# A state-space block on eight cores: the state at a core's first token by matmuls over tokens instead of a longer scan

**Profile.** How to read it: one execution, slowest core, us unless ns; L and a number is a source line. 1 busy time by engine, 2 the same in 40 slices (tenths; PEclk the granted TensorE clock), 3 DMA queues, 4 the chain that set the end, 5 groups by cost and what they waited for, 6 DMA issues and landing times. The chain is left out here.

```text
span 744.3 us, 6202 instructions; the slowest of 8 cores (740.4 to 744.3 us)
## 1 busy us (share of the span) xinstructions
PE 485.4 (65%) x1652; PEld 310.4 (42%) x1652; DVE 653.4 (88%) x1355; ACT 305.8 (41%) x488; POOL 430.6 (58%) x297
## 2 busy tenths in 40 slices
PE   0297999954377844687777479877498886842004
PEld 0175777711256632465533334433343443442003
DVE  5899755429999999999999999999999997759997
ACT  2321322246555644556554555554344452132002
POOL 0847234004977878678778677778678881029200
PEclk9998999965578865588767687877578886856556
DMA  8995222011226542163445176677445440000001
GB/s 251 341 260 186 85 83 83 4 36 29 51 61 119 104 89 40 27 126 109 99 125 123 43 185 175 186 161 211 99 89 124 127 100 0 1 0 0 0 1 56
DMA packets 25396, 74.24 MB, mean 100 GB/s; under 512 B 4034, under 2 KB 4418, under 8 KB 24274
## 3 DMA queue, kind: packets, MB, share of 16 engines
q1 hardware_dynamic: 25362, 73.85, 38.8%
HBM read 72.76 MB, written 1.08 MB: 99 GB/s over the span
## 5 line engine op out<-in xcount | busy, mean ns | idle before, releaser
L709 POOL TENSOR_TENSOR vy<-u_sb,bbc 128x512 f32<-128x512 f32 x256 | 343.3, 1354 | 145.4 <-DVE hring L862 93.5
L862 DVE TENSOR_TENSOR_SCAN hring<-bank,vy 128x512 f32<-128x512 f32 x256 | 304.6, 1215 | 8.7 <-issue 6.2
L598 ACT ACTIVATE bank<-dt_sb,alog 128x512 f32<-128x512 f32 x256 | 176.2, 691 | 208.7 <-DVE hring L862 205.2
L406 PE MATMUL bank<-idn,hring 128*128 128x128 f32 x512 | 96.4, 349 | 126.5 <-DVE hring L862 115.8
L406 PEld LDWEIGHTS bank<-idn,hring 128*128 128x128 f32 x512 | 75.5, 176 | 175.3 <-DVE hring L862 162.0
L343 PE MATMUL bank<-hT_part,w_parts 128*128 128x512 f32 x384 | 101.3, 421 | 13.2 <-POOL hT_part L693 10.9
L343 PEld LDWEIGHTS bank<-hT_part,w_parts 128*128 128x128 f32 x384 | 75.4, 198 | 36.3 <-POOL hT_part L693 12.4
L874 DVE SCALAR_TENSOR_TENSOR vy<-bank,ccm,vy 128x512 f32<-128x512 f32 x120 | 87.9, 732 | 0.2
L442 PE MATMUL bank<-wring,ccb 128*128 128x512 f32 x128 | 77.3, 756 | 3.2 <-issue 3.2
L686 POOL TENSOR_TENSOR w_parts<-wring,w_parts 128x1024 fp32r<-128x1024 f32 x16 | 42.9, 2687 | 56.1 <-DVE w_parts L779 36.4
L456 PE MATMUL bank<-wring,z_sb 128*128 128x512 f32 x128 | 72.6, 725 | 1.2 <-DVE z_sb L896 1.2
(11 more groups left out here) (141 smaller groups left out, 501.2 us busy)
## 6 DMA issues: line engine op xcount, KB each, us to landing
wring<-in_w_in SPq DMA_DIRECT2D x32, 512.0 KB, 3.9
bbc<-b_rows SPq DMA_DIRECT2D x64, 256.0 KB, 5.9
wring<-in_w_mod SPq DMA_DIRECT2D x32, 512.0 KB, 4.1
dt_sb<-in_w_mod_cols SPq DMA_DIRECT2D x8, 1024.0 KB, 12.6
wring<-in_w_out SPq DMA_DIRECT2D x16, 512.0 KB, 3.8
vy<-in_x SPq DMA_DIRECT2D x4, 512.0 KB, 8.6
u_sb<-in_x SPq DMA_DIRECT2D x1, 1024.0 KB, 10.2
out_y<-dt_sb SPq DMA_DIRECT2D x2, 512.0 KB, 3.1
```

The lines of the kernel that those rows point to most:

```text
L406: mm = pe.transpose(ps[4 + tt][:, j * P:(j + 1) * P], hring[:, (GK * step + j) % HR, M0 + tt * P:M0 + (tt + 1) * P], idn[:])
L598: act.activation(ps[6 + i % 2][:], dt_sb[:, kt, :], ACT.Exp, scale=alog[:, kt, n:n + 1]).then_inc(s["da_ready"], 1)
L709: pool.tensor_tensor(vslot(i), u_sb[:, kt % UR], bbc[:, step % BR], ALU.mult).then_inc(s["v_ready"], 1)
L862: dve.tensor_tensor_scan(hring[:, i % HR], ps[6 + i % 2][:], vslot(i), 0.0, ALU.mult, ALU.add).then_inc(s["scan_done"], 1)
```

**Timings so far.**

| what | before |
| --- | --- |
| median of 3 runs | 745.09 us (744.44 to 745.75) |
| the profiled execution's own time | 746.04 us |
| span of its slowest core | 744.3 us |
| VectorE busy | 653.4 us, 88% |
| TensorE busy (matmul) | 485.4 us, 65% |
| GpSimd busy | 430.6 us, 58% |
| ScalarE busy | 305.8 us, 41% |

**Task.**

```
mod = silu(c) @ wmod -> sa, ca, ga, sb, cb, gb          # six rows of 1024 per sequence
h   = layernorm(x) * (1 + ca) + sa
xi, z = split(h @ in_proj)                              # 2 x 2048 channels
xc  = silu(causal_conv4(xi))
dt_r, B, C = rmsnorm each of (xc @ x_proj)              # 64, 16, 16
dt  = softplus(dt_r @ dt_proj + dt_bias)
s[t, d, n] = exp(dt[t, d] * A[d, n]) * s[t-1, d, n] + dt[t, d] * B[t, n] * xc[t, d]      # A = -exp(A_log)
y[t, d] = sum_n s[t, d, n] * C[t, n] + D[d] * xc[t, d]
x   = x + ga * ((y * silu(z)) @ out_proj)
x   = x + gb * ffn(layernorm(x) * (1 + cb) + sb)        # 4 streams, 50 Sinkhorn rounds
```

**Modification.** The scans cover only a core's own 256 tokens and start from a state h0. That state is computed with tokens on partitions: the suffix sum S of dt after each prefix token (one reversed scan per channel tile), exp(-rate * S) for four states and two channel tiles at a time, weighted with u = dt * xc of the prefix, and contracted with B over the tokens. The exponents come from a product of S with a matrix that has the (exponentiated) rates on a diagonal, 64 channels at a time. 64 such units (16 quads of states and channel groups, 2 pairs of tiles, 2 token tiles) are spread over the steps up to step 47; the first six come ahead of the steps. GpSimd makes v for a step in one instruction of 4x256. The modulation rows use four column tiles of 32 and one summing product. In the first stage, the first weight splits and modulation columns are issued in another order, and silu(c) for the columns is held in PSUM (c_ps) instead of SBUF.

```diff
-HR, VR, UR, BR, WR = 6, 4, 8, 4, 5
+QN = 4
+QUADS = NG * N // QN
+UNITS = 4 * QUADS
+KR = P // 2
+HR, VR, UR, BR, WR, ER, AR = 8, 2, 8, 4, 5, 2, 2
...
+def units_by(step):
+    if step < -1:
+        return QN
+    return EARLY_UNITS if step < 0 else min(UNITS, 8 + 56 * step // 47)
...
+            def exponents(k):
+                quad, g, q, half, tt = unit_place(k)
+                if k % 4 == 0:
+                    pe.wait_ge(s["a_ready"], quad + 1)
+                pe.wait_ge(s["s_done"], GK * g + 2 * half + 2)
+                pair_free()
+                for j in range(2):
+                    kt = GK * g + 2 * half + j
+                    for r in range(2):
+                        rows_ = slice(r * KR, (r + 1) * KR)
+                        mm = pe.matmul(ps[r][:, j * TM:(j + 1) * TM], suffix(kt)[rows_, tt * P:(tt + 1) * P],
+                                       rates_of(quad)[rows_, 2 * half + j], start=True, stop=True)
+                mm.then_inc(s["x_mm"], 1)
+                in_pair.append((s["e_ready"], k + 1))
+
+            def contract(k):
+                quad, g, q, half, tt = unit_place(k)
+                pe.wait_ge(s["w_ready"], k + 1)
+                if k % 4 == 0 and quad:
+                    pe.wait_ge(s["c_ev"], quad)
+                for j in range(2):
+                    lo = 32 * (2 * half + j)
+                    mm = pe.matmul(ps[2][lo:lo + 32, :], ccm[:, tt, :], weighted(k)[:, j], start=(tt == 0), stop=(tt == 1))
+                mm.then_inc(s["c_mm"], 1)
+
+            def pick_h0(quad):
+                q = quad % (N // QN)
+                pe.wait_ge(s["c_ev"], quad + 1)
+                pair_free()
+                for i in range(QN):
+                    n = QN * q + i
+                    mm = pe.matmul(ps[0][:, i * GK:(i + 1) * GK], h0_rows[:, i * P:(i + 1) * P], idn[:, n::32],
+                                   start=True, stop=True)
+                mm.then_inc(s["h0_mm"], 1)
+                in_pair.append((s["h0_ready"], quad + 1))
...
-                for kt in dt_units(step):
-                    dt_product(kt)
                 if g and n == 0:
                     turn_y(g - 1)
                 turn_h(step)
-                for kt in z_units(step):
-                    project_z(kt)
-                for i in mod_units(step):
-                    mod_rows(i)
+                units = prefix_units(step)
+                for k in units[:1]:
+                    exponents(k)
+                for k in prefix_units(step - 1):
+                    contract(k)
+                for quad in full_quads(step - 2):
+                    if quad:
+                        pick_h0(quad)
+                for kt, half in z_halves(step):
+                    project_z(kt, half)
+                for kt in dt_units(step):
+                    dt_product(kt)
...
+                for m in part_units(step):
+                    mod_part(m)
+                for m in sum_units(step):
+                    mod_sum(m)
+                for k in units[1:]:
+                    exponents(k)
...
-                    k = q * (KH // QUARTERS) + a
-                    mm = pe.matmul(ps[2 + m % 2][:], ccb[:, k, :], wslot(W_MOD + i)[:, a * 512:(a + 1) * 512], start=(k == 0), stop=(k == KH - 1))
+                    for i in range(QUARTERS):
+                        k = i * (KH // QUARTERS) + a
+                        mm = pe.matmul(ps[0][32 * i:32 * i + 32, :], ccb[:, k, :], wslot(W_MOD + QUARTERS * m + i)[:, a * 512:(a + 1) * 512],
+                                       start=(a == 0), stop=(a == KH // QUARTERS - 1))
...
+            def exponentials(k):
+                act.wait_ge(s["x_mm"], k + 1)
+                if k >= ER:
+                    act.wait_ge(s["c_mm"], k - ER + 1)
+                act.activation(ering[:, k % ER].rearrange("p (c r j) -> p r c j", r=2, j=KR),
+                               x_pair[:].rearrange("p r (c j) -> p r c j", j=KR), ACT.Exp, scale=-1.0).then_inc(s["e_ready"], 1)
...
-                if i >= 2:
-                    act.wait_ge(s["scan_done"], i - 1)
-                act.activation(ps[6 + i % 2][:], dt_sb[:, kt, :], ACT.Exp, scale=alog[:, kt, n:n + 1]).then_inc(s["da_ready"], 1)
+                if step:
+                    act.wait_ge(s["scan_done"], GK * (step - 1) + 2 * half + 2)
+                for j in range(2):
+                    kt = GK * g + 2 * half + j
+                    if n == 0:
+                        act.wait_ge(s["dt_done"], kt + 1)
+                    ins = act.activation(ps[6 + half][:, j * TM:(j + 1) * TM], dt_sb[:, kt, M0:T], ACT.Exp, scale=alog[:, kt, n:n + 1])
+                ins.then_inc(s["da_ready"], 1)
...
+            def weigh(k):
+                quad, g, q, half, tt = unit_place(k)
+                lo = GK * g + 2 * half
+                pool.wait_ge(s["e_ready"], k + 1)
+                u = dt_sb[:, lo:lo + 2, tt * P:(tt + 1) * P].rearrange("p j (o d) -> p j o d", o=1).to_broadcast([P, 2, QN, P])
+                pool.tensor_tensor(weighted(k), weighted(k), u, ALU.mult).then_inc(s["w_ready"], 1)
+
+            def make_v(step):
                 g, n = divmod(step, N)
...
-                    if i >= VR:
-                        pool.wait_ge(s["scan_done"], i - VR + 1)
-                    pool.tensor_tensor(vslot(i), u_sb[:, kt % UR], bbc[:, step % BR], ALU.mult).then_inc(s["v_ready"], 1)
+                if step >= VR:
+                    pool.wait_ge(s["scan_done"], GK * (step - VR + 1))
+                lo = GK * g % UR
+                b = bbc[:, step % BR].rearrange("p (o t) -> p o t", o=1).to_broadcast([P, GK, TM])
+                pool.tensor_tensor(vslot(step), u_sb[:, lo:lo + GK], b, ALU.mult).then_inc(s["v_ready"], 1)
...
+            for step in range(1, STEPS):
+                make_v(step)
+                for k in prefix_units(step - 2):
+                    weigh(k)
...
-                    own.mark(dve.scalar_tensor_tensor(junk, modw[k % 4][:, i], 0.5, c_bc, ALU.mult, ALU.mult, accum_out=modc[:, i, k:k + 1]))
+                own.mark(dve.scalar_tensor_tensor(junk, modw[k % 4][:, i], 0.5, c_ps, ALU.mult, ALU.mult, accum_out=modc[:, i, k:k + 1]))
...
+            def suffix_sums(kt):
+                dve.wait_ge(s["dt_done"], kt + 1)
+                if kt >= 2:
+                    dve.wait_ge(s["u_turned"], kt - 1)
+                dve.tensor_tensor(u_pre[:, kt % 2], dt_sb[:, kt, 0:M0], xc_sb[:, kt, 0:M0], ALU.mult).then_inc(s["upre_done"], 1)
+                dve.wait_ge(s["upre_done"], kt + 1)
+                own.mark(dve.memset(xc_sb[:, kt, M0 - 1:M0], 0.0))
+                dve.tensor_tensor_scan(xc_sb[:, kt, M0 - 2::-1], ones[:, 0:1].to_broadcast([P, M0 - 1]), dt_sb[:, kt, M0 - 1:0:-1], 0.0, ALU.mult, ALU.add
+                                       ).then_inc(s["s_done"], 1)
...
-                dve.tensor_tensor(u_sb[:, kt % UR], dt_sb[:, kt], xc_sb[:, kt], ALU.mult).then_inc(s["u_done"], 1)
-
-            def reset_state(kt):
-
-                dve.wait_ge(s["u_done"], kt + 1)
-                ts(dt_sb[:, kt, M0:M0 + 1], dt_sb[:, kt, M0:M0 + 1], flags[:, 1:2], None, ALU.add).then_inc(s["dt_ready"], 1)
+                dve.tensor_tensor(u_sb[:, kt % UR], dt_sb[:, kt, M0:T], xc_sb[:, kt, M0:T], ALU.mult).then_inc(s["u_done"], 1)
...
-                dve.tensor_tensor_scan(hring[:, i % HR], ps[6 + i % 2][:], vslot(i), 0.0, ALU.mult, ALU.add).then_inc(s["scan_done"], 1)
+                bank, half = 6 + j // 2, j % 2
+                dve.tensor_tensor_scan(hring[:, i % HR], ps[bank][:, half * TM:(half + 1) * TM], vslot(step)[:, j], h0[:, step // QN, n % QN, j:j + 1],
+                                       ALU.mult, ALU.add).then_inc(s["scan_done"], 1)
```

More of the change, by code:

```diff
@@ L48 @@
 W_ALL = W_OUT + KD
-DT_GAP = 3
-DT_LAG = 2
+Z_FIRST = 4
+EARLY_UNITS = 6
+MOD_STEP = 31
 GATE_STEP = 1
@@ L74, in link, with prefix_units, unit_place, full_quads @@
         self.eng.wait_ge(self.sem, self.n)
[L77 to L98, removed]
+def units_by(step):
+    if step < -1:
+        return QN
+    return EARLY_UNITS if step < 0 else min(UNITS, 8 + 56 * step // 47)
+def prefix_units(step):
+    return range(units_by(step - 1), units_by(step))
+def unit_place(k):
+    quad, i = divmod(k, 4)
+    g, q = divmod(quad, N // QN)
+    pair, tt = divmod(i, 2)
+    return quad, g, q, pair, tt
+def full_quads(step):
+    return [k // 4 for k in prefix_units(step) if k % 4 == 3]
+def z_halves(step):
+    halves = []
+    for kt in range(Z_FIRST, KD):
+        first = 1 + 12 * (kt - Z_FIRST) // 5
+        if first <= step <= first + 1:
+            halves.append((kt, step - first))
+    return halves
+def dt_step(kt):
+    c = kt - GK
+    return 2 * c if c < GK else 3 * c - 3
+def dt_units(step, lag=0):
+    return [kt for kt in range(GK, KD) if dt_step(kt) + lag == step]
+def u_units(step):
+    units = []
+    for kt in range(GK, KD):
+        g = kt // GK
+        free = N * (g - 1) + 1 + kt % GK if g >= 2 else 0
```

(127 more changed lines are left out.)

328 lines of the change are left out of this document (203 added, 125 removed).

**Predicted.** It took VectorE to set the pace before and no engine alone in the first 48 steps after; 363 us of steps plus 12 us, 375 for about 421 us, and 5 to 10 us saved earlier gave 690 us, range 650 to 735 us.

**Effect.** Slower: a run takes 8.6% more time than it did.

The changed kernel takes 809.98 us (median of four executions) against 745.28 us for the kernel before: a ratio of 1.0859, 95% interval 1.0834 to 1.0884, 65 us slower. The profiled execution took 809.31 us; its slowest core has a span of 807.3 us, against 744.3 us before.

A forecast was written before the change was run, and what follows sets the result against it.

The forecast's parts named there:

- VectorE then needs about 5.2 us a step: In the 64 scan steps, VectorE's time per step after shorter scans and the added smaller work: about 5.2 us.
- the 145 us expected: VectorE's scans over 256 instead of 512 elements, about 0.65 us each: 256 x 0.565 = 145 us less.
- prefix products, suffix sums and smaller products give back some 10 us: On VectorE in the scan steps, this added work takes back some 10 us of what shorter scans save.
- no engine is alone; I take 6 us for 48 steps: First 48 scan steps: no single engine sets the pace, with prefix work on the other engines; 6 us a step.
- plus 12 us for the first prefix units: Ahead of the first scan: the first prefix units add 12 us to the scan stage.
- 4.7 us forecast: Last 16 scan steps: 4.7 us a step.
- 345 us: GpSimd's v and weighting of 64 blocks: about 6 us a step in the first 48, 345 us in all.
- 145 us forecast: TensorE's 256 products of 256 columns and 128 of 512: 289 us serially, 145 us if pairs on separate strips overlap.
- The strongest way to the other side: Small products do not overlap; TensorE, in order through four engines' handshakes, needs 8.5 us a step: about 805 us; slower: 0.13.
- about 421 us: Scan stage of the kernel before, taken as about 421 us, to be replaced by 375 us.
- the 6.3 us that they start from: VectorE's scan step in the kernel before: four scans of 1.215 us and two sums of 0.732 us, 6.3 us.
- 5 to 10 us: First stage: modulation columns reading PSUM may save 5 to 10 us.

**Why the prediction was wrong.**

The kernel became 65 us slower (809.98 against 745.28 us), outside the range of 650 to 735 us.

**The main cause, as far as it is shown.** The start states are computed in 64 prefix units, each a piece of work that crosses TensorE, ScalarE and GpSimd, and 58 of them are spread over the first 48 steps. The units after the first four cost 79 us: with only those four computed the kernel took 730.3 us (one execution), and the first 48 steps 331.7 us instead of 412.2 us. The second cost is that VectorE is held while GpSimd reads SBUF: with GpSimd's wide products replaced by constant fills of the same tiles the kernel took 759.3 us with fills of 1.9 us and 777.8 us with fills of 2.9 us, where the products take 2.5 us. So this is worth 32 to 50 us. With neither it took 679.0 us (one execution), 66 us less than before: this is what the change earns with its shorter scans, and the two costs together are larger.

**Step that failed: "VectorE then needs about 5.2 us a step".** VectorE was busy 315 us in the first 48 steps, 6.6 us each. Its scans came out near the estimate (0.734 us of record each, 181.4 us together, where 0.65 us was estimated), and 123 us of the 145 us expected did leave VectorE. But "prefix products, suffix sums and smaller products give back some 10 us" was mis-sized. A product with both inputs in SBUF takes 0.42 us alone, and 2.47 us where a GpSimd product of 2.90 us was under way. The six groups of small products and scans that prepare dt and u took 130 us, and 57 us once GpSimd only wrote; the kernel before had 52 us in the four groups that did this. So the 10 us would have been enough but for the holding, 73 us, which the prediction put at nothing. It took GpSimd's doubled width for free, because GpSimd's sum stayed the same. It overlooked that the width is how long VectorE can be made to wait. With each GpSimd product cut in four the kernel took 792.6 us, and the six groups 77 us. The Trainium skill says the same on its page "SBUF — State Buffer", section "Who interferes with whom": a VectorE instruction with two SBUF inputs contends with a GpSimd instruction that reads SBUF, and not with one that only writes it. The trace agrees, by the 0.42 us under fills and the 2.47 us under a product.

The kernel before already showed the holding. The first of its four products per channel tile has a mean of 1.204 us and a median of 1.51 us, where the next three, of the same size, take 0.67 us:

```profile
L836 DVE SCALAR_TENSOR_TENSOR tmp<-tmp 128x512 f32<-128x512 f32 x16 | 19.3, 1204 | 5.6 <-ACT tmp L577 5.4
```

**Step that failed: "no engine is alone; I take 6 us for 48 steps".** The steps took 8.6 us (412.2 / 48), while TensorE and VectorE were each busy 6.5 to 6.6 us of it. Each engine runs in its own fixed order, and the work crosses all four. The waits close a circle (what waited, for what; us in total, times, longest):

```profile
ACT bank_pair L859 <- DVE hring L1202: 117.7, 71, 7.7
DVE vy L1215 <- PE bank L596: 79.2, 28, 6.8
...
PE x_pair L500 <- ACT ering L824: 20.4, 7, 4.2
...
PE x_pair L522 <- ACT a_diag L807: 17.7, 10, 5.6
```

ScalarE's decays wait for scans, VectorE's sums wait for states turned by TensorE, and TensorE's products wait for ScalarE, which has them behind its decays. A sum of busy times, even the largest one, is no bound from above for such a step.

Which link of the circle makes the units' 79 us stays open. TensorE's own time comes nearest: with the units' contractions made twice, TensorE was busy 35 us longer in the first 48 steps, and these became 18.5 us longer. With the units left out TensorE was busy 123 us less there (190.5 for 313.9 us), which at the same rate would be some 65 of the 79 us. That is an estimate which no run confirms: making the units' products narrow took only 18 us of TensorE time away, at a granted clock of 0.67 for 0.83, and the kernel was slower (819.9 us). Exponentials cut to an eighth (42 us less on ScalarE) gave back 3 us on the slowest core and some 13 us on the median core; taking the modulation products out of the shared pair of banks gave nothing. The waits for the rates (a_diag, 17.7 us) were not tested. That it is the circle as a whole is argued from the waits, not shown by a run.

**Step that failed: "plus 12 us for the first prefix units".** The first scan started 26.3 us later (199.86 against 173.54 us). VectorE waited 15.57 us of it for the first h0, through four units one after another, with TensorE at a granted clock of 0.59 from 186.0 to 194.4 us: a unit's contractions took 1.92 us there, and 1.05 us right after it, at 1.00. Before that wait VectorE prepared all four channel tiles, and two of its instructions were held by the first units' GpSimd products (2.53 and 2.70 us for 0.40 and 0.68 us). With GpSimd only writing and one quad of units it still started at 191.5 us.

**What held.** The last 16 steps take 4.76 us for 4.7 us forecast, and GpSimd's two groups sum to 321 us for 345 us. The small products on separate strips of TensorE's array did overlap: the 256 exponent products took 92.0 us, 0.36 us each where a product of 256 columns on the whole array took 0.56 us, and the 128 contractions 0.56 us each where one of 512 columns took 1.13 us, 163 us together for 145 us forecast. The strongest way to the other side gave about 805 us, near the measured time, but partly by luck: its condition that these products do not overlap did not hold, and its 8.5 us of TensorE a step were 6.5 us of work and 2 us of waits. The waits between four engines, which it named too, are what was left of it.

**Terms of the sum.** The sum starts from "about 421 us" for the scan stage of the kernel before, which has 448.1 us in the trace (343.5 and 104.6 us). With that it would have come to about 663 us, further from the measured time. The 5.2 us a step do not follow from the 6.3 us that they start from, which less 145 us and plus 10 us over 64 steps gives 4.2 us. And the 64 products that pick h0, 18.0 us, are missing from what TensorE gets. The modulation columns that read PSUM fell from 29.6 to 19.5 us on VectorE, but the store that ends the first stage is issued at 159.8 us instead of 160.9 us: 1 us, not 5 to 10 us. Other waits set that stage.

**What to carry to other kernels.**

Before GpSimd gets wider instructions or more of them, list VectorE's instructions with two SBUF inputs that run beside them: each can be made to wait for the rest of the GpSimd instruction, and the group's mean in the profile (1.7 us for a product of 0.42 us, and 1.2 us for one of 0.67 us already in the kernel before) shows it at once. When work is moved from the one engine that is busy to three that have room, look at the waits of one step too, and not only at the busiest engine. A run with the moved work left out (730 us here) is the cheapest test of whether there is anything to gain.

**What the runs showed of the hardware.**

- A GpSimd instruction that only writes SBUF did not hold VectorE: the product of 128x256 took 0.425 us in the mean beside fills of 0.95 us each, and 1.696 us beside products of 2.4 to 2.6 us. A scan with both inputs in SBUF is held too (0.68 us alone, 2.72 us at most). The 256 state scans, with one input in PSUM, were not (0.72 to 0.75 us).
- The holding goes both ways: in the kernel before, a GpSimd product that takes 1.27 us in the median took 2.10 us when it began at 401.77 us under a VectorE product with two SBUF inputs (401.54 to 402.74 us).
- Less TensorE work came with a lower granted clock: with the units' products cut to an eighth, it fell in the first 48 steps from 0.83 to 0.67, and the untouched z products, as a group, rose from 52.5 to 70.4 us. With the contractions doubled it was 0.87 there.
- Four products on separate strips of 32 columns also ran together: the modulation's 64 products of 512 columns took 18.6 us after, and 77.3 us before on the whole array, 0.29 against 1.21 us each. The 8 products that sum their parts add 9.0 us.
